# The first block of a macaron layer reordered: scales, ranks, shared units, uses, adds and maxima

**Profiler page.** One profiled execution on the slowest core, in us unless ns is written; L12 is line 12 of the kernel. 1 busy time (PEld: TensorE's weight loads), 2 busy tenths in 40 slices (PEclk: granted clock), 3 DMA queues, 4 the chain that ended last, 5 costly groups with the idle time before them and its releaser, 6 DMA issues.

```text
span 1017.4 us, 19580 instructions
## 1 busy us (share of the span) xinstructions
PE 913.8 (90%) x6961; PEld 569.1 (56%) x6961; DVE 657.3 (65%) x1680; ACT 508.5 (50%) x824; POOL 394.3 (39%) x463
## 2 busy tenths in 40 slices
PE   3596989878897999999999999999999888969996
PEld 3475989655333444544444544445453347969864
DVE  5763335527886678887788787887868646324422
ACT  1142656422254566656656565565566654636532
POOL 6667545554650410002201005006510373665564
PEclk9787999989597999999999999999999996979999
DMA  9612546355110132400421201314000012536432
GB/s 302 214 54 85 174 134 169 93 163 119 42 38 15 55 79 49 96 3 1 130 51 39 58 3 55 97 31 96 4 3 1 26 50 88 173 115 169 128 84 67
DMA packets 84260, 85.36 MB, mean 84 GB/s; under 512 B 11732, under 2 KB 73444, under 8 KB 81700
## 3 DMA queue, kind: packets, MB, share of 16 engines
q1 hardware_dynamic: 50842, 55.08, 20.7%
q0 software_dynamic: 8192, 16.79, 5.9%
q10 hardware_dynamic: 25132, 12.26, 4.1%
HBM read 52.48 MB, written 37.45 MB: 88 GB/s over the span
## 4 chain that ended last, share of the span: by engine, by line
PE 54%; DMA 17%; DVE 11%; issue 7%; POOL 4%; ACT 2%; DVEq 2%; POOLq 2%; SPq 0%
PE banks L1895 10%; PE banks L1865 9%; PE banks L1878 9%; DMA region_c<-sorted_y,pos 9%; PE banks L1784 6%; PE banks L1796 5%; DMA region_b<-sorted_y,pos 4%; DVE nmax L1447 3%; PE banks L1881 2%; PE banks L1868 2%; ACT work L1055 2%; PE banks L1772 2%; DMA m_scr<-mp 1%; DVE nmax_late_keys L1447 1%; PE banks L1661 1%
## 5 line engine op out<-in xcount | busy, mean ns | idle before, releaser
L1055 ACT ACTIVATE work<-banks 128x1024 f32<-128x1024 f32 (+3 forms) x384 | 300.6, 812 | 219.2 <-PE banks L1881 166.6
L1447 DVE TENSOR_REDUCE nmax<-banks 128x1 f32<-128x512 f32 (+3 forms) x432 | 271.5, 665 | 62.3 <-PE banks L1868 34.6
L1865 PE MATMUL banks<-ks,qs 75*128 75x512 bf16 (+3 forms) x576 | 178.7, 341 | 12.6 <-DVE nmax L1447 5.2
L1878 PE MATMUL banks<-qs,ks 78*128 78x512 bf16 (+3 forms) x576 | 156.1, 333 | 9.1 <-DMA qs<-m_scr 5.9
L1895 PE MATMUL banks<-work,vaug 128*9 128x512 f32 (+3 forms) x1536 | 163.5, 498 | 0.0
L801 POOL DMA_INDIRECT sorted_x<-region_b,pos x112 | 111.9, 999 | 118.6 <-DVEq L1276 63.0
L1334 DVE COPY region_c<-w 128x512 f32 x184 | 73.4, 440 | 114.2 <-PE banks L1796 105.4
L1447 DVE TENSOR_REDUCE nmax_late_keys<-banks 128x1 f32<-128x384 f32 (+3 forms) x176 | 109.4, 637 | 42.7 <-PE banks L1868 38.2
L1865 PEld LDWEIGHTS banks<-ks,qs 75*128 75x128 bf16 x576 | 56.0, 100 | 132.5 <-DVE nmax L1447 66.5
L1784 PE MATMUL banks<-xTp,region_c 128*128 128x128 f32 x736 | 104.4, 288 | 2.6 <-ACT xTp L952 2.4
L1881 PE MATMUL banks<-identb,maskb 128*128 128x128 bf16 x512 | 104.0, 223 | 0.0
(11 more groups left out here) (203 smaller groups left out, 1178.8 us busy)
## 6 DMA issues: line engine op xcount, KB each, us to landing
xld<-sorted_x SPq DMA_DIRECT2D x92, 128.0 KB
sorted_y<-ysb ACTq DMA_DIRECT2D x92, 128.0 KB
qs<-q_scr SPq DMA_DIRECT2D x36, 192.0 KB
ks<-k_scr SPq DMA_DIRECT2D x36, 192.0 KB
q_scr<-qp SPq DMA_DIRECT2D x15, 256.0 KB
region_c<-q_scr SPq DMA_DIRECT2D x12, 192.0 KB
region_c<-k_scr SPq DMA_DIRECT2D x12, 192.0 KB
k_scr<-kp SPq DMA_DIRECT2D x9, 256.0 KB
```

The lines of the kernel that those rows point to most:

```text
L1055: nc.scalar.activation(pT[s % 2][pair][:, :, 0:w], ps_s[pair][:, :, 0:w], ACT.Exp).then_inc(s_e, 1)
L1447: nc.vector.tensor_reduce(dst, ps_in_turn[SLOT["bank", u * NB + n]][:, 0:len(pieces) * w].rearrange("p (h j) -> p h j", j=w), axis=AXX, op ...
L1865: last = mm(dst, qs[g][0:PASS1_ROWS, h, it * P:(it + 1) * P], ks[g][0:PASS1_ROWS, h, j0:j0 + w], start=True, stop=not diagonal)
L1878: last = mm(ps_s[pair][:, j, 0:w], ks[g][:, h, jt * P:(jt + 1) * P], qs[g][:, h, i0:i0 + w], start=True, stop=not diagonal)
```

**Starting point.**

- time, median of 3 runs (lowest to highest): 1018.42 us (1017.79 to 1022.6)
- the profiled execution's own time / its span: 1019.16 us / 1017.4 us
- TensorE busy (PE) / weight loads (PEld): 913.8 us (90%) / 569.1 us (56%)
- VectorE / ScalarE / GpSimd busy: 657.3 (65%) / 508.5 (50%) / 394.3 us (39%)
- TensorE's granted clock, mean over the span: 0.946 of full speed
- bytes moved by transfers: 85.36 MB, 84 GB/s on average

**Computes.**

```
x = x + 0.5 * ffn(layernorm(x))      # first block
x = x + attention(layernorm(x))      # 16 heads of 8, causal, a bias that grows with the key's position
x = x + 0.5 * ffn(layernorm(x))

def ffn(x):                          # 4096 tokens of 128 features
    gates = softmax(x @ router_w)                       # 14 routed experts
    top_v, top_i = top_k(gates, 2)                      # normalised over the two
    routed = sum over the two of gate_e * expert_e(x)   # silu((x/rms(x) * rw_e) @ W1_e) @ W2_e, 256 hidden
    return routed + sum over 2 shared experts of expert_s(x)
```

**Patch.** The first block of the program is reordered; the third block and the attention's steps keep their code.

- **Row scales.** `ffn_norms(0, ...)` becomes `first_scales`: for each of batches 0 and 1 one sum and one power give `rr`, released at once; the router's `inv_rms` follow for 16 tiles together and release their own semaphore. VectorE normalises the first group's four chunks right after the statistics of batches 0 and 1. The second group's statistics, scales (`row_scales`, on VectorE) and tiles come behind the first group's `place`; GpSimd normalises no tiles.
- **Choice.** `choose_half` multiplies, finds maxima and indices for eight tiles at a time, as soon as two chunks' logits are there; the first group's second half goes to a bank of its own.
- **Ranks first.** TensorE runs the first group's `ranks` and eight shared units (`FRONT_UNITS`) ahead of the second group's transposes and logits. VectorE's list is written out without the tables.
- **24 shared units** run ahead of the pairs, six behind, two among the first banks of the second unit.
- **Two uses a pair:** the eight uses come behind pairs 17 to 20, in two PSUM banks by turns; queries and keys are cut at pairs 19 to 22.
- **Adds.** VectorE adds the first group's parts 4 and 5 ahead of the late units and 6 and 7 behind them. It adds two parts of the second group, at steps 4 and 5, and GpSimd six.
- **Maxima.** `max_rows(0, 1)` stands ahead of SyncE's two waits.

```diff
-SHARED_OF = (NH * CHUNKS // 2, NH)
+SHARED_OF = (6 * NH, NH)
...
-PROLOGUE_PAIRS = [17, 18, 19, 20, 21, 22]
-DVE_PARTS = 4
-STEPS_ADD_AT = [0, 1, 2, 3]
+PROLOGUE_PAIRS = [17, 17, 18, 18, 19, 19, 20, 20]
+DVE_PARTS = 2
+STEPS_ADD_AT = [4, 5]
+GAP_PARTS = 2
...
-UNIT_BANKS = [4, 7, 10, 13, 16, 19, 22, 25, 28, 31]
+UNIT_BANKS = [NB + 1, NB + 5]
...
+POOLS_CHUNKS = range(CHUNKS, CHUNKS)
+FRONT_UNITS = 2 * NH
...
         def use_bank(i):
+            if i < len(NEXT_BATCHS) and i % 2 == 0:
+                return ps_o
...
             max_rows(0, 0)
+            max_rows(0, 1)
 
             sp.wait_ge(ffn[0].add, BLOCKS + DVE_PARTS // TOP_K)
             sp.wait_ge(s_padd, 1)
...
+            def first_scales():
+                o = ffn[0]
+                for b in range(GT // BT):
+                    v = slice(b * BT, (b + 1) * BT)
+                    pool.wait_ge(o.mv, b + 1)
+                    nc.gpsimd.tensor_scalar(var_eps[:, v], mv[:, v, 1], 1.0 + RMS_EPS, RMS_EPS * LN_EPS,
+                                            ALU.mult, ALU.add)
+                    pool.drain()
+                    nc.gpsimd.tensor_tensor(rr[:, v], var_eps[:, v], minus_half[:, v], ALU.pow)
+                    pool.drain().then_inc(o.rr, 1)
...
-                elif f == 0 and move == 8:
-                    pool.wait_ge(o.lg, CHUNKS)
...
                 if f == 0:
-                    for part in range(5):
-                        choose(0, part)
+                    for half in range(2):
+                        choose_half(0, half)
+                    choose(0, 4)
                     for part in range(5):
                         place(0, part)
-                    for c in range(POOLS_CHUNKS.stop, CHUNKS):
+                    add_shared(0, NH)
+                    for b in range(GT // BT, BATCH):
+                        dve.wait_ge(s_x[b], 16)
+                        statistics(b * BT, BT, b * BT, mv)
+                    dve.drain()
+                    row_scales(GT, GT)
+                    for c in range(GC, CHUNKS):
                         chunk_normed(f, c)
+                    add_shared(1, 2 * NH)
+                    for half in range(2):
+                        choose_half(1, half)
+                    choose(1, 4)
+                    add_shared(2, 3 * NH)
+                    for part in range(5):
+                        place(1, part)
+                    add_shared(3, 4 * NH)
                     bias_parts()
+                    add_shared(4, 5 * NH)
+                    dve.wait_ge(s_wrt, 48)
+                    scale_weights(range(E_ROUTED))
...
-            for n in range(NB):
-                reduce_bank(0, 0, n)
+            for n in range(NB + EARLY):
+                if n == NB:
+                    join_maxima(0)
+                    use(0, 0, len(START) - 1, 0, "max", None)
+                reduce_bank(n // NB, n // NB, n % NB)
...
+                    ranks(f, 0)
+                    for n in range(FRONT_UNITS):
+                        shared_unit(n)
                     for c in range(GC, CHUNKS):
                         transposes(f, c)
...
+                    if f == 0 and n == late:
+                        pe.wait_ge(s_free, 1 + len(NEXT_BATCHS))
```

More of the change, by code:

```diff
@@ L681, in _ @@
             load_rows(UNITS - 1)
-            with sp.Fori(0, BATCH - 1) as b:
-                max_rows(b, 1)
+            for b in range(BATCH - 1):
+                if b:
+                    max_rows(b, 1)
                 max_rows(b, 2)
@@ L1171, in by_tile, with choose_half @@
                     return a.rearrange("p e t -> p t e")
+                def choose_half(r, half):
+                    tiles = slice(half * GT // 2, (half + 1) * GT // 2)
+                    if r == 0:
+                        dve.wait_ge(o.inv, 1)
+                    dve.wait_ge(o.lg, CHUNKS if r else (half + 1) * GC // 2)
+                    nc.vector.tensor_tensor(
+                        lg[:, tiles, :],
+                        ps_lg(f, r * GC + half * GC // 2).rearrange("p (r t e) -> p r t e", r=GROUPS, t=GT)[:, r, tiles, 0:E_ROUTED],
+                        inv_rms[:, r * GT + tiles.start:r * GT + tiles.stop].unsqueeze(2).to_broadcast(
+                            [P, GT // 2, E_ROUTED]), ALU.mult)
+                    dve.drain()
+                    for t in range(tiles.start, tiles.stop):
+                        nc.vector.max(mx8[:, t, :], lg[:, t, :])
+                    dve.drain()
+                    for t in range(tiles.start, tiles.stop):
+                        nc.vector.max_index(ix8[:, t, :], mx8[:, t, :], lg[:, t, :])
                 def choose_tiles(first, end, chunks):
@@ L1410, in finish @@
                     add_shared(CHUNKS - 1, late + late_units)
[L1412 to L1413 removed]
+                if f == 0:
+                    for i in range(len(ADD_AT[f]), len(ADD_AT[f]) + GAP_PARTS):
                         add_part(f, 0, i)
@@ L1423, in run_ffn @@
                 if f == 0:
-                    return late_unit, finish, add_rest
+                    for i in range(len(ADD_AT[f]) + GAP_PARTS, TOP_K * BLOCKS):
+                        add_part(f, 0, i)
+                    return late_unit, finish
                 finish()
@@ L1761, in run_ffn @@
                     logits(f, CHUNKS - 1)
-                    for n in range(shared):
+                    for n in range(FRONT_UNITS, shared):
                         shared_unit(n)
@@ L1912, in use @@
                 ps_m = use_bank(base + i)
-                pe.wait_ge(s_free, base + i + 1)
+                pe.wait_ge(s_free, max(1, i) if not base and i < len(NEXT_BATCHS) else base + i + 1)
                 held_by = HELD_BY.get(("use", base + i))
```

125 lines of the change are left out of this document (53 added, 72 removed).

**Predicted.** TensorE's waits bound the kernel, with GpSimd's chain late next. Scales at 300.7 instead of normalising at 318.41 gain 17.7, less 2.5 for slow restart: 1019.16 to 1004.0, as median 1003 us; range 993 to 1012.

**Outcome.** New time over old: 0.9934, so faster.

The median of twenty executions of the changed kernel is 1011.74 us (1006.91 to 1021.10); twenty of the kernel before, run beside them, have 1018.15. The ratio is 0.9934, 95% interval 0.9911 to 0.9957: 6.4 us faster. The forecast was 1003, some 15 us faster; its range, 993 to 1012, just holds the time. The second rival, "the front gains nothing", had 1010.7 with GpSimd's scales at 308.1; the time is 1.0 us from it, and the scales came at 307.2.

A forecast was written before the change was run, and what follows sets the result against it.

The forecast's parts named there:

- second rival: Front of the kernel gains nothing, GpSimd's chain keeps its times and grows 8.8 us, scales at 308.1; 1010.7 us, chance 0.25.
- the shift of GpSimd's chain: GpSimd from second scatter to second gather: everything comes 5.4 us earlier, bounds 2 and 11.
- The rows: First pair of routed tiles: rows in DRAM since about 82, so pairs start at 88.3 instead of 92.27.
- The 24th unit: Last shared unit ahead of the pairs: ends at 87, bounds 82 and 95, and lets the second scatter start then.
- third rival: Front runs at half clock, a unit costing 3.56 us, sixteen units adding 28.5; 1031.5 us, chance 0.07.
- The gather's path: GpSimd's first gather: follows the pairs' last store by 4.57 us and starts 4 to 6 us earlier.
- GpSimd's sum: GpSimd up to the second batch's scales: second gather ends 268.8, adds 30.7 us, scales 2.2, faster gather 2; scales at 300.7.
- two parts given to GpSimd: Second group's adds: GpSimd takes six parts instead of four, 8.8 us more, 30.7 in all.
- the 38 banks: First maxima banks, without shared units between them: VectorE's reductions bound them at 27.5 us instead of 35.2.
- the low clock behind VectorE's wait: TensorE behind VectorE's wait at its normalising: restarts at a lower clock, charged 2.5 us.
- Two uses a pair: Eight uses in pairs 17 to 20, keys cut during the last pairs: first bank at 214.4, 8.4 us earlier.
- fourth rival: SyncE's wait only moves from the maxima to the last group's rows, gaining nothing; 1018 us, chance 0.05.

The follow-up runs named there:

- e4: Changed kernel with 16 shared units ahead of the pairs and ten among the 38 banks, as before; ratio to the kernel before 0.9906.
- e13: Changed kernel with four adds parts on VectorE, 16 shared units ahead of the pairs and ten among the banks; ratio to the kernel before 0.9862.
- e5: Changed kernel with GpSimd's memset moved behind the gather's first moves, 22 instead of 18 of them ahead of norm(0); ratio to the kernel before 0.9944.
- e11: Changed kernel with four of the second group's eight adds parts on VectorE (steps 2 to 5), four on GpSimd; 1002.80 us, ratio to the kernel before 0.9846.
- e15: Changed kernel with four adds parts on VectorE and no first-group adds in VectorE's gap; ratio to the kernel before 0.9861.
- e6: Changed kernel with the second unit's maxima back behind SyncE's wait for GpSimd's last add and the row loads; ratio to the kernel before 1.0116.
- e7: Changed kernel with second scatter's gate at 16 units, memset behind the gather's first 22 moves, second batch's scales before the last adds part; ratio to before 0.9898.
- e8: Changed kernel with second scatter's gate at 16 units, memset behind the gather's first 22 moves, four adds parts on VectorE; ratio to the kernel before 0.9874.
- e12: Changed kernel with four adds parts on VectorE and the memset behind the gather's first 22 moves, gate at 24 units; ratio to the kernel before 0.9870.

**Why the prediction was wrong.**

The failed step is the shift of GpSimd's chain. The prediction has the second scatter start at 87 and the first gather "4 to 6 us earlier", and takes 5.4 us of shift from there into every later time: scales, first bank, second gather, normalising. There was no shift. The scatter started 2.4 us later than before instead of 2.2 earlier, the gather 2.5 later, and the second gather 1.9 later (214.87 for 213.01). Three terms of that step failed.

- *The rows.* The pairs were to "start right behind it, as their rows have lain in DRAM since about 82", the first at 88.3. I took 1.54 us a move from 32.5 on (from first to last start it is 31 steps, so 1.59) and did not ask whether the loads would still be running. The rows come at 90 to 92 whatever the units do (e4, e13).
- *The 24th unit,* which lets the second scatter go, ended at 90.74 for 87. The second group's logits were as late as forecast (57.7, 5.5 later than before for 5), but the sixteen units behind them took 33.1 us (31.6 in the kernel before), not 28.5 and two short waits: there is one wait of 2.00 us for VectorE's sum (77.18), and the granted clock was low twice, 0.50 from 48 to 60, behind a wait of 3.12 us (47.27), and 0.53 to 0.62 from 78 to 82, behind that of 2.00. So a part of the third rival came true.
- *The gather's path.* The gather was taken to follow the pairs' last store, so that it gains what the pairs gain. In the kernel before it starts 6.15 us behind GpSimd's own memset, and that behind the last move of the second scatter; in the kernel after likewise (141.21, 142.16, 148.65). Even a scatter that starts at 87 would have brought the gather 2.2 us, not 4 to 6. e5 shows it: with the memset out of the way the gather starts at 142.58, the pairs' stores being there already.

The memset of the kernel before, between the last move of the second scatter (138.58) and the first of the gather (146.19):

```profile
139.54 0.49 POOL L880 MEMSET vaug<- 128x128 f32 x1
```

The rest of GpSimd's sum held: second gather 58.7 us (61.2 less 2 forecast), adds 30.2 (30.7), scales 2.4 (2.2). So the scales were 6.5 us late, at 307.2 for 300.7, and that is the error at the normalising. VectorE was late as well: first bank 223.08 for 214.4, its own arrival 301.8 for 294.0. Since both engines came late, the wait between them still came out about as forecast (5.54 for 6.7), which is luck and no test of the sum. The normalising alone doesn't account for the whole miss of the median, 8.7 us; the profiled execution lies 4.8 under the median, so the two can't be set against each other more closely.

What came true is in the main the second rival, which had a chance of 0.25.

The two parts given to GpSimd were sized right (8.8 us, measured 30.2 - 21.9 = 8.3), and the wait that they end in was forecast. What the prediction didn't draw from it is that the edit is a loss: GpSimd is the engine that comes last. Taking them back (e11) gives 0.9 per cent, some 9 us by the medians, of which the two profiles show 6 at the scores and 4.8 over the whole span.

Right were: ranks first (32.84, 8 us earlier forecast, 7.4 measured), the second scatter tied to the 24th unit, the 38 banks in 27.7 (27.5), the stall of the maxima gone, VectorE idle at its normalising and put down to GpSimd, the TensorE wait between the groups (4 to 6 forecast, 5.72), the low clock behind VectorE's wait (2.5 charged, 1.5 seen against e11), and nothing changed behind: from the normalising to the end 699.0 us before and 697.7 after.

"Two uses a pair" was forecast to bring the first bank from 222.84 to 214.4, 5.4 of the 8.4 us by the shift. It came at 223.08, because the shift was not there. From GpSimd's scales of batch 0 to the first bank it is 38.3 us (184.74 to 223.08) for 40.6 before, 2.3 less where 3.0 were forecast; whether the uses bring that was not tried. e11 is faster than the maxima alone (0.9846 for 0.9919), by a difference that the intervals only just bear; those of e13 and e15 (0.986) overlap with it. Which of the other edits (ranks first, two uses a pair) brings it I can't say.

The fourth rival (the wait only moves) had the right suspect in the wrong kernel: SyncE's wait for the adds costs TensorE 25 us where the maxima stay behind it (e6).

**What to carry to other kernels.**

Before work is put ahead of a step, find what its data wait for: a queue of moves that starts earlier into a stretch of heavy loads may end where it ended before. Where two engines meet at one point, shift work between them only after both arrivals are known without the other (here a run that left out part of GpSimd's moves told VectorE's own). An edit that reorders a queue is worth what the rest of the kernel makes of it: the same three lines were worth 0.8% alone and 1.8% beside the others. And follow a chain engine by engine: the gather here hung on its own engine's queue, not on the store that it needs.

**What the runs showed of the hardware.**

GpSimd's memset of 128 partitions x 128 elements with a stride has a row of 0.34 to 0.49 us, but the next instruction starts 6.14 to 6.15 us behind its end where that is a move and nothing else is waited for (twelve kernels), and 7.20 where that next instruction is an addition instead of a move (e5, e7, e8, e12). The memsets at the program's start show no such gap. The Trainium skill, "GPSIMD Engine Reference", section "2.1 Instruction dispatch", tells of about 6 us without a row at the first call of a freshly loaded kernel. The size agrees; whether it is that or the memset's own length no run here shows.
